# Global attentions: later slots for a head's combining work on VectorE, and layouts in three parts

**Profiler page.** The page is one execution under the profiler, slowest core; times in us unless marked ns, Lnnn a source line. Parts: engine busy times, 40 slices in busy tenths (PEclk is TensorE's granted clock), DMA queues, the critical chain, the costliest instruction groups (busy, mean ns, idle before and its releaser), DMA issues. The chain is left out here.

```text
span 2539.7 us, 46377 instructions; the slowest of 8 cores (2517.0 to 2539.7 us)
## 1 busy us (share of the span) xinstructions
PE 2185.2 (86%) x16081; PEld 1338.7 (53%) x16081; DVE 1611.3 (63%) x3959; ACT 1376.4 (54%) x3070; POOL 863.4 (34%) x801
## 2 busy tenths in 40 slices
PE   3599989548998999989899899999578797899984
PEld 1577777235554555545555455555246454455542
DVE  3588878365776767767667676777233553678752
ACT  4288888302665656656556565656412452366661
POOL 1111101001675666656666565666400000100000
PEclk9799999656999999989999999999876797699995
DMA  4322222114003030030302103010112100111111
GB/s 132 81 46 46 51 38 40 26 26 94 13 12 89 13 76 25 12 85 13 83 19 50 51 13 89 12 48 16 51 57 48 21 1 13 14 30 29 25 27 25
DMA packets 100835, 104.46 MB, mean 41 GB/s; under 512 B 71128, under 2 KB 89274, under 8 KB 97314
## 3 DMA queue, kind: packets, MB, share of 16 engines
q1 hardware_dynamic: 100602, 101.49, 17.8%
HBM read 44.58 MB, written 26.63 MB: 28 GB/s over the span
## 5 line engine op out<-in xcount | busy, mean ns | idle before, releaser
L1541 DVE TENSOR_REDUCE a_part_max<-a_psM 128x1 f32<-128x448 f32 (+1 forms) x1600 | 988.2, 673 | 330.9 <-PE a_psM L1407 328.9
L1514 ACT ACTIVATE a_prob<-a_psS 128x448 f32<-128x448 f32 (+1 forms) x1800 | 825.3, 540 | 462.5 <-PE a_psS L1421 458.9
L1312 POOL TENSOR_TENSOR a_sums<-a_prob 128x448 f32<-128x448 f32 x672 | 761.5, 1152 | 441.3 <-ACT a_prob L1514 441.0
L1407 PE MATMUL a_psM<-a_KS,a_QS 96*128 96x448 f32 (+1 forms) x1792 | 664.1, 393 | 56.3 <-DVE a_part_max L1541 50.6
L1421 PE MATMUL a_psS<-a_QS,a_KS 97*128 97x448 f32 (+1 forms) x1800 | 687.9, 397 | 7.5 <-ACT a_prob L1514 3.8
L1421 PEld LDWEIGHTS a_psS<-a_QS,a_KS 97*128 97x128 f32 x1800 | 341.6, 193 | 294.7 <-ACT a_prob L1514 152.4
L1407 PEld LDWEIGHTS a_psM<-a_KS,a_QS 96*128 96x128 f32 (+1 forms) x1792 | 345.6, 195 | 132.8 <-DVE a_part_max L1541 95.9
L1436 PE MATMUL a_psO<-a_prob,a_V 128*32 128x448 f32 (+1 forms) x3456 | 414.3, 552 | 0.0
L512 ACT ACTIVATE na_S<-na_S,na_low 112x280 f32<-112x280 f32 x448 | 223.6, 524 | 61.9 <-DVE na_low L544 59.4
L446 PE MATMUL na_psT<-ident,na_S 112*100 112x112 f32 (+1 forms) x1344 | 202.5, 263 | 15.7 <-ACT na_probT L500 13.2
L435 PE MATMUL na_psS<-na_KS,na_QS 128*112 128x280 f32 x448 | 170.6, 383 | 23.7 <-DMA na_KS<-scratch_na_qk 20.1
(11 more groups left out here) (275 smaller groups left out, 1749.2 us busy)
## 6 DMA issues: line engine op xcount, KB each, us to landing
scratch_a_part<-a_O SPq DMA_DIRECT2D x56, 224.0 KB
a_sides<-scratch_a_part SPq DMA_DIRECT2D x8, 1568.0 KB, 7.6
scratch_na_qk<-np_parts SPq DMA_DIRECT2D x14, 448.0 KB, 2.8
na_QS<-scratch_na_qk SPq DMA_DIRECT2D x64, 98.0 KB
na_KS<-scratch_na_qk SPq DMA_DIRECT2D x64, 98.0 KB
a_KS<-a_k_hi SPq DMA_DIRECT2D x16, 392.0 KB
a_QS<-a_q_hi SPq DMA_DIRECT2D x16, 392.0 KB
scratch_a_den<-a_D SPq DMA_DIRECT2D x224, 1.8 KB
```

Source lines behind the costliest of these rows:

```text
L1312: pool.tensor_tensor(sums[:, k % SUMS, :], prob[:, n % PROBS, :], prob[:, (n + 1) % PROBS, :], ALU.add).then_inc(paired, 1)
L1407: mm = pe.matmul(psM[0:QC, bank + i, 0:KB], QS[u % 2][SPLIT_ROWS, QC * c:QC * (c + 1)], KS[u % 2][SPLIT_ROWS, KB * kb:KB * (kb + 1)], star ...
L1514: act.activation(prob[:, n % PROBS, :], psS[:, n % RING, 0:TB], ACT.Exp, scale=scale).then_inc(exp_done, 1)
L1541: dve.tensor_reduce(part_max[0:QC, seg[0] % 2, at:at + len(pairs)], psM[0:QC, bank:bank + len(pairs), 0:KB], AX.X, ALU.max).then_inc(item_ ...
```

**Old kernel.**

| | before |
|---|---|
| median of 3 runs | 2540.18 us |
| profiled execution | 2541.46 us |
| its span, slowest core (core 3) | 2539.7 us |
| cores | 2517.0 to 2539.7 us |
| PE busy | 2185.2 us (86%) |
| DVE busy | 1611.3 us (63%) |
| ACT busy | 1376.4 us (54%) |
| POOL busy | 863.4 us (34%) |
| maxima, L1541 DVE | x1600, 988.2 us busy |
| scores, L1421 PE | x1800, 687.9 us busy |
| scores for the maxima, L1407 PE | x1792, 664.1 us busy |

**Reference program.**

```python
def _L2_attn_ref(x, w_qkv, w_out, b_out, ...):
    qkv = x @ w_qkv.T
    q, k, v = jnp.split(qkv, 3, axis=-1)
    q, k, v = (to_heads(q), to_heads(k), to_heads(v))
    sim = jnp.einsum('bhid,bhjd->bhij', q, k) * scale
    attn = jax.nn.softmax(sim, axis=-1)
    o = jnp.einsum('bhij,bhjd->bhid', attn, v)
    ...

def _L3_attn_ref(x, qkv_w, proj_w, proj_b):
    ...
    attn = jnp.einsum('bhnd,bhmd->bhnm', q, k) * scale
    attn = jax.nn.softmax(attn, axis=-1)
    out = jnp.einsum('bhnm,bhmd->bhnd', attn, v)
    ...
```

**Modification.** Three things change in both attentions' schedule. In the first attention (APART) the six layouts of a head go out two at a time at slots 40, 65 and 90 of the head before, and no longer all at once at slot 4 of it (head 1: ahead of all slots; head 4: some slots behind the projections that it needs). In the second all six stay together at slot 4, head 1's too, which went out ahead of all slots. Counted from AFTER (slot 8 of the next head in the first attention, slot 4 in the second), VectorE takes the denominators at 20 instead of 12, the sides at 22, 26 and 30 instead of 15, 19 and 23, and the division at 46 instead of 30; SyncE reads the inverse back at 33 instead of 25. The load of sides and denominators stays at 1.

```diff
--- before.py
+++ after.py
@@ -1214,12 +1214,13 @@
 
     def slot_of(m):
         return min(n for n in range(-1, SLOTS) if issued(n) > m)
-    layout_at = {1: -1}
-    for u in range(2, HEADS):
-        layout_at[u] = NCH * steps * (u - 1) + 4
-        if u // qk.per >= 1:
-            layout_at[u] = max(layout_at[u], slot_of(projects_of[u // qk.per][-1]) + 6)
-    layouts = {n: u for u, n in layout_at.items()}
+
+    layouts = {}
+    for u in range(1, HEADS):
+        for k, after in enumerate((40, 65, 90) if APART else (4, 4, 4)):
+            layout_at = NCH * steps * (u - 1) + after
+            assert u // qk.per == 0 or layout_at > slot_of(projects_of[u // qk.per][-1])
+            layouts.setdefault(layout_at, []).append((u, k))
 
     def at(lag):
         out = {}
@@ -1236,7 +1237,7 @@
     LAST_END = DEN_END if APART else END
 
     AFTER = NCH * steps + LAST_END + 1 - NCH
-    T_LOAD, T_DEN, T_REC, T_REC_BACK, T_ADD, T_DIVIDE, T_NORMED = (AFTER + x for x in (1, 12, 13, 25, 15, 30, 31))
+    T_LOAD, T_DEN, T_REC, T_ADD, T_REC_BACK, T_DIVIDE, T_NORMED = (AFTER + x for x in (1, 20, 21, 22, 33, 46, 47))
     ADD_SLOTS = 4
     LAST_SLOT = SLOTS - NCH * steps + T_NORMED + 1
 
@@ -1321,15 +1322,13 @@
                     sp.dma_start(QS[u % 2][MAX_ROW:MAX_ROW + 1, QC * c:QC * (c + 1)].bitcast(F32),
                                  neg[0:QC, k % 2, c - first:c - first + 1].bitcast(F32)).then_inc(row_loaded[k % 2], 16)
 
-            def lay_out(u):
+            def lay_out(u, k):
                 if u >= 2:
-
                     sp.wait_ge(exp_done, NCH * steps * (u - 1))
                 if u // qk.per >= 1:
                     sp.wait_ge(item_done, projects_of[u // qk.per][-1] + 1)
-                for x in (1, 0):
-                    for dst, part_of in qk.layouts(u, x):
-                        sp.dma_start(dst, part_of).then_inc(laid_out[u % 2], 16)
+                for dst, part_of in [*qk.layouts(u, 1), *qk.layouts(u, 0)][2 * k:2 * k + 2]:
+                    sp.dma_start(dst, part_of).then_inc(laid_out[u % 2], 16)
 
             def store(g):
                 u, s = divmod(g, steps)
@@ -1373,8 +1372,8 @@
                              ).then_inc(normed_stored, 16)
             PER_STORE = 16 * (1 + SIDES) if APART else 16
             for n in range(-1, LAST_SLOT):
-                if n in layouts:
-                    lay_out(layouts[n])
+                for u, k in layouts.get(n, ()):
+                    lay_out(u, k)
                 for m in items_at(n) if n < SLOTS else ():
                     if m in rows_of:
                         load_row(rows_of[m])
```

**Predicted.** The prediction took TensorE to set the pace in the first attention. It summed 54 us from heads 1 to 6, 2 us from head 7 and 4 us from the second attention to 60 us, giving 2480 us, range 2464 to 2503 us.

**Effect.** The kernel now needs 2.3% less time.

| | before | after |
|---|---|---|
| median | 2540.18 us | 2480.56 us |
| profiled execution | 2541.46 us | 2488.18 us |
| its span, slowest core | 2539.7 us (core 3) | 2486.4 us (core 2) |
| PE busy | 2185.2 us | 2162.7 us |
| DVE busy | 1611.3 us | 1613.9 us |

The kernel became faster: the ratio of the times is 0.9765, with a 95% interval from 0.9743 to 0.9787. The work of VectorE is the same; it is done at other times. The profiled execution after is the slowest of its five, so the traces show 53.3 us of difference and the medians 59.6 us.

A forecast was written before the change was run, and what follows sets the result against it.

The forecast's parts named there:

- TensorE bounds the first attention, and a head loses some 11 us near one spot.: First attention: TensorE sets the pace; heads from head 1 on take about 148 us against 137 us for head 0.
- One spot, two causes: the wait for the denominators, and the burst that delays them.: First attention, start of head: layouts delay the denominators, VectorE waits 6.44 us, TensorE stops 5.34 us; the change removes both causes.
- the eight slots of the denominators: First attention: VectorE comes for the denominators 8 slots later, about 6 us at 0.78 us a slot.
- the later read-back: First attention: the inverse gets 13 slots, 10 us, from issue to use, instead of 5.
- Heads 1 to 6 give back 9 us each, head 7 another 2 us.: First attention: heads 1 to 6 give back 54 us together; head 7, with no layouts beside it, 2 us.
- The second attention gains 4 us.: Second attention: seven waits add up to 23.5 us, most left to its unchanged tail; 4 us gained.
- Most of the waits for the denominators stand behind the last slot and stay.: Both attentions: most of the 74.4 us and 23.5 us of waits stays, behind the last slot or in the tail.
- The rival, rows of maxima late behind layouts at mid-head.: First attention: three 3 us stops per head plus slow clock cost 126 us, about 2606 us; slower by over 2%: 0.04.

**Why the prediction was right in its sum, and wrong in one of its terms.**

The prediction was 2480 us; the kernel takes 2480.56 us, and 2540.18 us before. The main cause of the gain is in the first attention, which takes 59.3 us less over seven heads (1041.7 to 982.4 us, mean of eight cores, between the first output stores of heads 0 and 7). At the start of each head the layouts of the next head, the load of the sides and the denominators, a row load (the maxima that the next step's scores need), VectorE's coming for the denominators and its division by the inverse stood in each other's way. Their waits stopped TensorE, and behind the long stops its granted clock was 0.50. The change took the layouts away from there and let VectorE come later. On the slowest cores TensorE is idle for 38.1 us less in these heads, and busy for 26.8 us less with the same matmuls. Both parts are needed: the layouts alone gain 25.5 us in the first attention (kernel 2511.38 us), the later slots alone 23.4 us (2519.59 us), both 59.3 us.

- *TensorE bounds the first attention, and a head loses some 11 us near one spot.* The bound was right. The heads that combine another now take 138.0 to 138.9 us (151.4 us where the projections of the second group of heads stand too), at a granted clock of 1.00. Before, in head 2 on core 3, TensorE stopped for 5.34 us, until 942.13 us, and the clock took a part beside it. The stretch behind the stop, and the matmul of the scores in it and behind it, show this:

```profile
942.00:949.00 7.00, 6.87 (x28) 4.13 (x29) 5.55 (x10) 2.90 (x6) 2.77 (x2) 0.50 0.02 4
...
942.66 0.57 PE L1421 MATMUL a_psS<-a_QS,a_KS 97*128 97x448 f32 x1
...
949.70 0.37 PE L1421 MATMUL a_psS<-a_QS,a_KS 97*128 97x448 f32 x1
```

From 942.13 to 949.70 us TensorE worked at half the clock, which costs by estimate half of these 7.6 us, 3.8 us. The Trainium skill, "TensorE: Matmul & The Clock Gate", Part 1, gives the array two rates, 2.4 GHz when busy and 1.2 GHz by default; the granted clock of 0.50 from 942 to 949 us and of 1.00 from 950 us, with matmuls starting some 0.37 us apart there and 0.21 us here, agrees.

- *One spot, two causes: the wait for the denominators, and the burst that delays them.* This was too simple. With the later slots alone VectorE's wait was gone, and TensorE waited 26.1 us in 6 times for row loads: the burst had made SyncE late, and they now stood behind the large load of the sides when they were needed. That wait had hidden under the stop for VectorE. With the layouts alone, the early division held up the store of the head, the store the layouts, and the layouts a row load. When adding the sides, read-back, division and store also came later, the first attention fell from 1016.2 to 987.8 us; the later coming for the denominators was then worth only 5.4 us more. The prediction gave the eight slots of the denominators the main part and the later read-back a passing one; once the layouts are out of the way, the runs turn this round. The longest stop before had nothing to do with the denominators either. In head 3 the burst goes out later, behind the projections, and holds back the inverse instead (timeline before, core 3):

```profile
1100.83 0.57 SPq L1332 DMA_DIRECT2D a_KS<-a_k_hi  x1
...
1115.17 0.60 SPq L1367 DMA_DIRECT2D a_sides<-scratch_a_rec  x1
...
1118.83 0.98 DVE L1577 TENSOR_TENSOR a_whole<-a_whole,a_sides 128x784 f32<-128x784 f32 x1 [7.77 <-DMA a_sides<-scratch_a_rec]
...
1120.39 0.74 PE L1407 MATMUL a_psM<-a_KS,a_QS 96*128 96x448 f32 x1 [6.83 <-DVE a_part_max L1541]
```

- *Heads 1 to 6 give back 9 us each, head 7 another 2 us.* Measured: 59.3 us in seven heads, of which the last step, without layouts beside it, gave 2.6 us, so 9.4 us for each of the others. Predicted were 56 us in all.
- *The second attention gains 4 us.* This is the step that failed, in its sign: it lost 6.8 us (248.6 to 255.4 us). The prediction read only VectorE's wait for the denominators there and didn't follow SyncE's program. In a head of 50 slots, 16 slots later brings the store of the finished head from slot 35 to slot 1 of the head after, ahead of the layouts at slot 4, and it waits for VectorE's division. In the head read the layouts go out 1.5 us later, TensorE stops for them for 2.37 us, and the granted clock falls to 0.50 behind it. With this store alone moved behind the layouts, the second attention took 241.8 us and the kernel 2467.61 us. So the term as meant, later slots for VectorE, is worth 6.8 us, and a cost of 13.6 us that no term named lay over it.
- *Most of the waits for the denominators stand behind the last slot and stay.* That they stay is right: there VectorE waited 37.09 and 14.5 us before and waits 36.9 and 13.8 us now. "Most" holds for the second attention (14.5 of 23.5 us) and not for the first, where 37.09 of 74.4 us are one half and the other 37.3 us stood in the heads and went away. The sum doesn't use this share.
- *The rival, rows of maxima late behind layouts at mid-head.* It did not happen with the change: in the first attention TensorE has no wait for a row load. Even all six layouts in one burst at slot 65 left the first attention at 982.1 us. It is real at other places, though: with the burst at slot 4 and the later slots, and behind two layouts that the late store had pushed to the row load of slot 40.

By the stretches the gain is 59.3 - 6.8 = 52.5 us, where the mean span of the eight cores fell by 53.8 us and the profiled execution by 53.3 us. The medians differ by 59.6 us, since the profiled execution of the changed kernel was the slowest of its five. That the predicted time lies within 1 us of the measured one is therefore partly luck: 60 us were made up of 56 and 4, and the traces show 59.3 less 6.8.

**What to carry to other kernels.**

Where several transfers and several waits stand at one place, the longest wait in the profile hides the others: list all that is queued behind the burst and when each is needed, since the second wait comes out when the first is taken away. Where a schedule is given as fixed slots after a piece of work, work out modulo the length of the shortest piece where each slot falls, for each engine's program, the queue that issues transfers above all. A blocking wait there delays whatever stands behind it, even if that is ready: here the layouts of the second attention, by 1.5 us in the head read, at a cost of 13.6 us over its heads.

**What the runs showed of the hardware that was not expected.**

Short stops of TensorE had quite different prices. With a stop of 1.23 us at 923 us and one of 0.57 us at 926 us the granted clock from 925 to 930 us was 0.50; with a single stop of 0.78 us at 922 us it stayed at 1.00 from 920 to 930 us. In the second attention a stop of 2.37 us was followed by 4 us at 0.50, and one of 0.52 us, in the kernel with the store moved, by no fall in the mean of its head's 36 us (1.00). What decides between the two was not tried.
